# Hypergraph convolution on one core: a second buffer for the incidence, both ends reordered, and in the loop the inverses between the variance's steps, a weighing behind the squares and another order on ScalarE

## The chip, the core and the metric

The kernel runs on one core of a Trainium2 chip. The core has five engines with a queue each: TensorE (PE, matrix products, with its weight loads shown as PEld), VectorE (DVE), ScalarE (ACT), GpSimd (POOL) and SyncE (SP, which here issues all transfers). Each works its own instructions off in order and waits for the others by semaphores. The metric is the device time of one execution in microseconds, the median of three runs.

## The reference, cut to what matters

For each of 128 graphs with 128 nodes and 256 features:

```python
def hypergraph_conv(x, adj, W, b):           # H: 128 x 128 incidence of a graph
    H = (adj != 0);  w = adj[:, 0, :]        # the first row is the edges' weight
    Dn = 1 / (H @ w);  Be = 1 / H.sum(axis=nodes)      # 0 where the sum is 0
    m = Be * (H.T @ (x @ W.T))
    return Dn * (H @ m) + b
h = relu(hypergraph_conv(x, adj, W1, b1))    # 256 -> 512
h = layer_norm(h, gamma, beta)
y = hypergraph_conv(h, adj, W2, b2) + x      # 512 -> 256
out = layernorm(x + y)                       # no gamma, no beta
```

All in float32; the kernel splits the operands of most products into a high and a low part.

## The kernel before

The graphs are worked in 32 groups of four. For one group, S = H B^-1 H^T comes from bfloat16 products in `square_incidence` (L1032): the transposed incidence `inc_t_bf` times `edge_inc`, which is the same matrix weighed with B^-1 in three bfloat16 parts. GpSimd makes the high part (`weigh_high`, L411, the product at L415) and ScalarE the two others (L584), after GpSimd has split the inverse into parts (`split_inverses`, L398). VectorE multiplies S by D^-1 (`scale_at`, L727, at_sb). Then u = x^T A (`make_u`), the hidden layer in four blocks of 128 columns (`hidden`, L1061), whose results ScalarE takes out with ReLU (`h_block`, L527, h_sb), v = h W2 (`second`, L1103), and y = A v (`mix`, L1127). The products of `hidden`, `second` and `mix` are each made three times, high with high, high with low, low with high: ScalarE makes the high parts (h_hi, v_hi, u_hi, at_hi), VectorE and GpSimd the low ones (h_lo, v_lo, u_lo; at_lo). The layer norm of h is applied behind `second`, as a factor per node: ScalarE squares h (L545), GpSimd adds the four blocks of squares (`add_pair`, L423, twice, and `add_squares`, L432), TensorE transposes the sum (`turn_squares`, L1091), VectorE sums it over the columns (`sum_squares`, L757) and makes the variance in four small steps (h_mean, mean_sq, h_raw, h_var, L764 to L779), GpSimd takes the power -1/2 (`h_scale`, L438, h_rstd), and VectorE makes v_sb from it (L787). The layer norm at the end takes mean and variance on VectorE (z_stats, z_mv), the power on GpSimd (`z_scale`, L445 and L448, z_rstd), a shift on VectorE (z_shift, L817), and the result on ScalarE (L599).

The order on each engine is written by hand, as a body per group (`iteration` of each engine) that `over_groups` (L237) runs: groups 0 and 1 as straight code, then a hardware loop over pairs of groups, then the last four straight, with bodies of their own for group 0 (`first_iteration`) and group 31 (`last_iteration`). In the body of group g TensorE does S of group g+1, the sums of group g+2, the hidden layer and `second` of group g, `mix` of group g-1, and transposes the incidence of group g+3. So the incidence of a group (`incidence`, L696) is written by VectorE while two later stages read it: the transposes (L1000) and the sums (L1026). It has one buffer, `inc_bf`, and VectorE waits for both readings of the group before:

```python
wait(dve, inc_turned, g)
wait(dve, sums_done, g)
```

The orders that the change touches, in a body of the loop: on GpSimd xb_sb (L374), h_rstd, xb_sb, the split of the inverse, `weigh_high`, the two additions of squares, `add_squares`, z_var and z_rstd, group_w, at_lo (L387). On VectorE the variance, the incidence, at_sb, two v_sb, the sums (L712), two v_sb, the inverses (L718 to L724), v_lo, h_lo, z_sb, v_lo, h_lo and the rest. On ScalarE h_sb, h_sb, v_hi, h_hi, h_sb, v_hi, h_sb, h_hi, two squares.

## Time and profile before

| | us |
|---|---|
| median of three runs (lowest, highest) | 546.9 (546.65, 547.58) |
| the profiled execution, its own time | 544.63 |
| its span, from first to last instruction | 542.8 |
| busy: TensorE, its weight loads | 529.0, 494.0 |
| busy: VectorE, ScalarE, GpSimd | 442.7, 442.2, 443.7 |
| mean granted TensorE clock, as a share of full speed | 0.994 |

The profile is of one execution. It lists every instruction with start and duration; rows of one engine can overlap by up to 0.1 us, because an instruction begins while the one before it writes its last results. A duration includes time in which an instruction has begun but is blocked. "Idle before" is time in which the engine had nothing to do, with the instruction whose end released it. Names such as h_sb or ps_v are the tiles of the program, read as output <- inputs.

### The profile page before, as it was taken

To read this page: it belongs to the slowest core of one execution; us is meant where nothing else is said; L and a number is where in the kernel's file an instruction comes from. 1 tells how busy PE (TensorE), PEld (TensorE's weight loads), DVE (VectorE), ACT (ScalarE), POOL (GpSimd) and SP (SyncE) were. 2 spreads that over 40 slices of the span, in tenths; PEclk is the share of its full clock that TensorE was granted. 3 is DMA by queue.
4 is the path that set the end of the run, shared out by engine and by line. 5 is a ranking of instruction groups with operands and counts; after the bars stand their busy time and mean duration, and the time that the engine had idled before them with its cause. 6 is when DMAs were issued, how large, how long until landed. Compare 5 with 4: busy or idle time off the path is not lost. (4 is left out here: it accounts for less than half of the span.)

```text
span 542.8 us, 14054 instructions
## 1 busy us (share of the span) xinstructions
PE 529.0 (97%) x4130; PEld 494.0 (91%) x4130; DVE 442.7 (82%) x1050; ACT 442.2 (81%) x816; POOL 443.7 (82%) x487
## 2 busy tenths in 40 slices
PE   8899999999999999999999999999999999999993
PEld 7699999999999999999999999999999999999982
DVE  4667898878889788889878889888888978878886
ACT  4848998888988888889888899888888988887751
POOL 4568888889888888988888988888988888888553
PEclk9989999999999999999999999999999999999998
DMA  8124343234243234244234444324424413323112
GB/s 251 55 79 100 97 118 79 78 114 116 78 116 100 63 108 116 77 116 113 57 101 116 100 93 116 86 71 114 116 77 116 98 65 109 97 74 85 40 39 79
DMA packets 60777, 51.86 MB, mean 96 GB/s; under 512 B 6484, under 2 KB 56408, under 8 KB 60760
## 3 DMA queue, kind: packets, MB, share of 16 engines
q1 hardware_dynamic: 60760, 51.65, 34.8%
q8 instruction: 8, 0.13, 0.1%
q14 instruction: 9, 0.07, 0.0%
HBM read 34.80 MB, written 16.84 MB: 95 GB/s over the span
## 5 line engine op out<-in xcount | busy, mean ns | idle before, releaser
L1122 PE MATMUL ps_v<-w_hi,h_hi 128*128 128x258 f32 x512 | 135.5, 286 | 0.0
L1122 PE MATMUL ps_v<-w_lo,h_hi 128*128 128x256 f32 x512 | 133.1, 283 | 0.0
L532 ACT ACTIVATE h_sb<-hid,b_col 128x512 f32<-128x512 f32 x128 | 87.3, 683 | 48.8 <-PE hid L1082 48.7
L423 POOL TENSOR_TENSOR sq_pair<-h_sq 128x512 f32<-128x512 f32 x63 | 98.6, 1584 | 32.2 <-ACT h_sq L545 32.2
L1122 PE MATMUL ps_v<-w_hi,h_lo 128*128 128x258 f32 x512 | 105.6, 288 | 0.0
L1082 PE MATMUL hid<-u_hi,w_hi 128*128 128x512 f32 x256 | 102.9, 402 | 0.0
L1082 PE MATMUL hid<-u_hi,w_lo 128*128 128x512 f32 x256 | 99.8, 390 | 0.0
L1122 PEld LDWEIGHTS ps_v<-w_hi,h_hi 128*128 128x128 f32 x512 | 98.2, 192 | 0.1
L1122 PEld LDWEIGHTS ps_v<-w_lo,h_hi 128*128 128x128 f32 x512 | 97.0, 189 | 0.0
L599 ACT ACTIVATE out_sb<-z_sb,z_shift,z_rstd 128x256 f32<-128x256 f32 x120 | 62.5, 590 | 36.9 <-DVE z_shift L817 36.9
L751 DVE TENSOR_TENSOR h_lo<-h_sb,h_hi 128x1024 fp32r<-128x1024 f32 x64 | 86.2, 1346 | 4.2 <-ACT h_hi L540 4.1
L374 POOL TENSOR_TENSOR xb_sb<-x_sb,b_half 128x512 f32<-128x512 f32 x64 | 82.8, 1295 | 0.0
L1122 PEld LDWEIGHTS ps_v<-w_hi,h_lo 128*128 128x128 f32 x512 | 79.6, 191 | 0.1
L1082 PE MATMUL hid<-u_lo,w_hi 128*128 128x512 f32 x256 | 78.9, 389 | 0.0
L584 ACT ACTIVATE edge_inc<-inc_t_bf,inv_rest 128x128 bf16<-128x128 bf16 x232 | 70.9, 399 | 0.0
L540 ACT ACTIVATE h_hi<-h_sb 128x1024 fp32r<-128x1024 f32 x64 | 67.4, 1053 | 1.0
L545 ACT ACTIVATE h_sq<-h_sb 128x1024 f32<-128x1024 f32 x64 | 63.8, 1045 | 0.0
L1056 PE MATMUL hid<-at_sb,x_sb 128*128 128x128 f32 x496 | 60.5, 275 | 0.0
L1056 PEld LDWEIGHTS hid<-at_sb,x_sb 128*128 128x128 f32 x496 | 58.1, 192 | 0.0
L1082 PEld LDWEIGHTS hid<-u_lo,w_hi 128*128 128x128 f32 x256 | 48.1, 188 | 10.3 <-DVE u_lo L744 0.2
L787 DVE SCALAR_TENSOR_TENSOR v_sb<-ps_v,h_rstd,t_all 128x256 f32<-128x256 f32 x128 | 55.5, 476 | 1.5 <-issue 0.3
L1082 PEld LDWEIGHTS hid<-u_hi,w_hi 128*128 128x128 f32 x256 | 48.0, 188 | 9.4 <-ACT h_sb L532 0.4
(142 smaller groups left out, 1123.5 us busy)
## 6 DMA issues: line engine op xcount, KB each, us to landing
x_sb<-in_x SPq DMA_DIRECT2D x32, 512.0 KB, 6.1
out<-out_sb SPq DMA_DIRECT2D x30, 512.0 KB, 2.9
adj_sb<-in_adj SPq DMA_DIRECT2D x32, 256.0 KB, 6.1
d_inv_all<-d_inv_rows SPq DMA_DIRECT2D x30, 256.0 KB, 5.2
w_rows<-in_L_gnn_W SPq DMA_DIRECT2D x2, 512.0 KB, 5.5
out<-out_sb SPq DMA_DIRECT2D x3, 256.0 KB, 2.1
d_inv_rows<-d_inv SPq DMA_DIRECT2D x30, 2.0 KB, 1.4
gamma_all<-in_L_gnn_gamma SPq DMA_DIRECT2D x1, 256.0 KB, 6.8
```

What stands on the lines that cost most here:

```text
L374: nc.gpsimd.tensor_tensor(xb_sb[:, p, 2 * q:2 * q + 2], x_sb[:, p, 2 * q:2 * q + 2], b2_half[:, :, :], ALU.add).then_inc(xb_ready, 1)
L423: nc.gpsimd.tensor_tensor(sq_pair[:, i], h_sq[:, 2 * i], h_sq[:, 2 * i + 1], ALU.add).then_inc(pair_ready, 1)
L532: nc.scalar.activation(h_sb[:, hb], ps_hid[hb % 2][:, :], ACT.Relu, bias=b1_col[:, hb:hb + 1]).then_inc(h_ready, 1)
L540: nc.scalar.activation(h_hi[:, two], h_sb[:, two], ACT.Copy).then_inc(h_hi_ready, 1)
L545: nc.scalar.activation(h_sq[:, two], h_sb[:, two], ACT.Square).then_inc(sq_ready, 1)
L584: last = nc.scalar.activation(edge_inc[:, p, part, j], inc_t_bf[:, p, j], ACT.Copy, scale=inv_rest[:, part - 1, j:j + 1])
L599: nc.scalar.activation(out_sb[:, p, b], z_sb[:, b], ACT.Identity, scale=z_rstd[:, p, b:b + 1], bias=z_shift[:, p, b:b + 1]).then_inc(out_r ...
L751: nc.vector.tensor_tensor(h_lo[:, two], h_sb[:, two], h_hi[:, two].bitcast(F32), ALU.subtract).then_inc(h_lo_ready, 1)
L787: nc.vector.scalar_tensor_tensor(v_sb[:, b], ps_v[:, b, 0:d_in], h_rstd[:, b:b + 1], t_all[:, :], ALU.mult, ALU.add).then_inc(v_ready, 1)
L1056: last = nc.tensor.matmul(u_bank(k, off, db)[:, j * P:(j + 1) * P], x_sb[:, p, j, db * P:(db + 1) * P], at_sb[:, p, j], start=True, stop=True)
L1082: last = nc.tensor.matmul(acc[:, :], w[:, db, cols], u[:, db], start=(i == 0), stop=(i == len(terms) - 1))
L1122: last = nc.tensor.matmul(ps_v[:, b, 0:n], h[:, hb, nodes_b], w[:, hb, 0:n], start=(piece == 0 and i == 0), stop=(piece == 2 and i == 1))
```

## The change

1. `inc_bf` gets a second buffer, by the parity of the group. VectorE then waits for the readings of the group before the last one. In group 0 the incidence of group 3 moves from behind the second h_lo to behind at_sb, and on TensorE the sums of group 2 move behind the first ten products of `second` and the transposes of group 3 behind its second block. The sums of group 2 wait for a semaphore of their own, set by the first of ScalarE's two copies.
2. In the loop VectorE does the sums and inverses of group g+2 between the steps of the variance.
3. In the loop GpSimd does `weigh_high` behind `add_squares`.
4. In the loop ScalarE does the third h_sb ahead of the first h_hi, and the fourth ahead of the second v_hi.
5. In group 31 the sums of squares are transposed (into ps_adj) and summed on VectorE, as in the loop, where TensorE had multiplied by a column of ones; and `z_variances` of group 30's second half goes behind v_sb of group 31.

```diff
-        inc_bf = sb("inc_bf", [P, G4, P], BF16)
+        inc_bf = sb("inc_bf", [P, 2, G4, P], BF16)
...
                 if exists(k, off + 2):
                     split_inverses(k, off + 2)
-                    weigh_high(k, off + 2)
                 add_pair(k, off, 0)
                 add_pair(k, off, 1)
                 add_squares(k, off)
+                if exists(k, off + 2):
+                    weigh_high(k, off + 2)
                 z_scale(k, off - 1, (0, 1))
...
                 v_high(k, off - 1, 0)
+                h_block(k, off, 2)
                 h_high(k, off, 0)
-                h_block(k, off, 2)
+                h_block(k, off, 3)
                 v_high(k, off - 1, 1)
-                h_block(k, off, 3)
                 h_high(k, off, 1)
...
             def incidence(k, off):
-                wait(dve, inc_turned, g)
-                wait(dve, sums_done, g)
-                nc.vector.tensor_scalar(inc_bf[:, :, :], adj_sb[:, p], 0.0, None, ALU.not_equal
+                wait(dve, inc_turned, g - 1)
+                wait(dve, sums_done, g - 1)
+                nc.vector.tensor_scalar(inc_bf[:, p], adj_sb[:, p], 0.0, None, ALU.not_equal
...
             def first_iteration(k, off):
                 scale_at(k, off + 1)
+                incidence(k, off + 3)
                 h_low(k, off, 0)
...
                 h_low(k, off, 1)
-                incidence(k, off + 3)
                 read_sums(k, off + 2)
...
             def last_iteration(k, off):
-                h_means(k, off, (0,))
-                h_variances(k, off, (0,))
+                sum_squares(k, off)
+                h_moments(k, off, (0,))
                 z_moments(k, off - 1, 1)
-                z_variances(k, off - 1, 1)
-                h_means(k, off, (1,))
-                h_variances(k, off, (1,))
+                h_moments(k, off, (1,))
                 v_rows(k, off, 0)
                 v_rows(k, off, 1)
+                z_variances(k, off - 1, 1)
                 z_rows(k, off, 0)
                 z_shifts(k, off - 1, (1,))
...
                 sum_squares(k, off - 1)
-                h_means(k, off - 1, (0, 1))
-                h_variances(k, off - 1, (0, 1))
+                h_mean_of(k, off - 1, both)
+                if inverted:
+                    read_sums(k, off + 2)
+                h_mean_square(k, off - 1, both)
+                if inverted:
+                    safe_sums(k, off + 2)
+                h_raw_of(k, off - 1, both)
+                if inverted:
+                    invert(k, off + 2)
+                h_var_of(k, off - 1, both)
                 if exists(k, off + 3):
                     incidence(k, off + 3)
+                if inverted:
+                    invert_degrees(k, off + 2)
                 scale_at(k, off + 1)
                 v_rows(k, off - 1, 0)
-                if exists(k, off + 2):
-                    read_sums(k, off + 2)
                 v_rows(k, off - 1, 1)
-                if exists(k, off + 2):
-                    inverses(k, off + 2)
...
             def turn_squares(k, off):
                 wait(pe, sq_all_ready, g + 1)
+                if not exists(k, off + 1):
+                    wait(pe, at_ready, g + 1)
...
-                sums(k, off + 2)
                 pe.wait_ge(w2_lo_ready, 2)
                 second(k, off, 0, (0, 1))
-                turn_incidence(k, off + 3)
+                sums(k, off + 2)
                 second(k, off, 0, (2,))
                 second(k, off, 1)
+                turn_incidence(k, off + 3)
                 second(k, off, 2)
...
-                sum_last_squares()
+                turn_squares(k, off)
                 second(k, off, 3)
```

What this does to the order of the instructions is best seen in group 1, whose body is that of the loop written out. On GpSimd, from the last step of the split to at_lo, before (edge_inc is `weigh_high`, sq_pair an addition of squares):

```order
L408 TENSOR_TENSOR inv_rest<-inv_rest,inv_bf 128x4
L415 TENSOR_TENSOR edge_inc<-inc_t_bf,inv 128x512
L423 TENSOR_TENSOR sq_pair<-h_sq 128x512 x2
L432 TENSOR_TENSOR sq_all<-sq_pair 128x512
L445 TENSOR_TENSOR z_var<-z_mv,eps 128x4
L448 TENSOR_TENSOR z_rstd<-z_var,minus_half 128x4
L380 COPY group_w<-edge_parts 128x12
L387 TENSOR_TENSOR at_lo<-at_sb,at_hi 128x512
```

and now, where L407 to L449 are the lines that were L406 to L448:

```order
L409 TENSOR_TENSOR inv_rest<-inv_rest,inv_bf 128x4
L424 TENSOR_TENSOR sq_pair<-h_sq 128x512 x2
L433 TENSOR_TENSOR sq_all<-sq_pair 128x512
L416 TENSOR_TENSOR edge_inc<-inc_t_bf,inv 128x512
L446 TENSOR_TENSOR z_var<-z_mv,eps 128x4
L449 TENSOR_TENSOR z_rstd<-z_var,minus_half 128x4
L381 COPY group_w<-edge_parts 128x12
L388 TENSOR_TENSOR at_lo<-at_sb,at_hi 128x512
```

The weighing edge_inc has gone from ahead of the additions sq_pair to behind sq_all, ahead of z_var and z_rstd.

On VectorE, in the same group, from h_mean to d_inv, before:

```order
L764 TENSOR_SCALAR h_mean<-ps_v 128x4
L767 TENSOR_TENSOR mean_sq<-ps_v,h_mean 128x4
L776 SCALAR_TENSOR_TENSOR ps_v<-ps_v,mean_sq 128x4
L779 TENSOR_SCALAR h_var<-ps_v 128x4
L701 TENSOR_SCALAR inc_bf<-adj_sb 128x512
L739 TENSOR_TENSOR at_sb<-ps_adj,d_inv_all 128x512
L787 SCALAR_TENSOR_TENSOR v_sb<-ps_v,h_rstd,t_all 128x256 x2
L712 TENSOR_REDUCE ps_v<-ps_y 128x8
L787 SCALAR_TENSOR_TENSOR v_sb<-ps_v,h_rstd,t_all 128x256 x2
L718 TENSOR_SCALAR safe<-ps_v 128x8
L722 RECIPROCAL inv<-safe 128x8
L724 SCALAR_TENSOR_TENSOR d_inv<-ps_v,inv 128x4
```

and now:

```order
L778 TENSOR_SCALAR h_mean<-ps_v 128x4
L716 TENSOR_REDUCE ps_v<-ps_y 128x8
L784 TENSOR_TENSOR mean_sq<-ps_v,h_mean 128x4
L722 TENSOR_SCALAR safe<-ps_v 128x8
L791 SCALAR_TENSOR_TENSOR ps_v<-ps_v,mean_sq 128x4
L729 RECIPROCAL inv<-safe 128x8
L797 TENSOR_SCALAR h_var<-ps_v 128x4
L705 TENSOR_SCALAR inc_bf<-adj_sb 128x512
L734 SCALAR_TENSOR_TENSOR d_inv<-ps_v,inv 128x4
L754 TENSOR_TENSOR at_sb<-ps_adj,d_inv_all 128x512
L811 SCALAR_TENSOR_TENSOR v_sb<-ps_v,h_rstd,t_all 128x256 x4
L938 TENSOR_TENSOR v_lo<-v_sb,v_hi 128x512
```

The reduction 128x8, safe, inv and d_inv have moved ahead of v_sb, the first three between h_mean and h_var.

On TensorE, in group 0, in the products of `second`, before (inc_bf into ps_adj are the transposes of group 3's incidence):

```order
L1122 MATMUL ps_v<-w_lo,h_hi 128x256
L1122 MATMUL ps_v<-w_hi,h_hi 128x258
L1122 MATMUL ps_v<-w_lo,h_hi 128x256
L1000 MATMUL ps_adj<-ident_bf,inc_bf 128x128 x4
L1122 MATMUL ps_v<-w_hi,h_lo 128x258 x2
L1122 MATMUL ps_v<-w_hi,h_hi 128x258
```

and now (count_w and edge_parts are the sums of group 2, which stood ahead of all products of `second`):

```order
L1148 MATMUL ps_v<-w_lo,h_hi 128x256
L1148 MATMUL ps_v<-w_hi,h_hi 128x258
L1148 MATMUL ps_v<-w_lo,h_hi 128x256
L1059 MATMUL ps_y<-count_w,inc_bf 128x3 x4
L1061 MATMUL ps_y<-edge_parts,inc_t_bf 128x3 x4
L1148 MATMUL ps_v<-w_hi,h_lo 128x258 x2
L1148 MATMUL ps_v<-w_hi,h_hi 128x258
L1148 MATMUL ps_v<-w_lo,h_hi 128x256
```

The transposes left their place between the high and the low products of the first block, and the sums have taken it.

## Rows read from the trace of the kernel before

**Rows 1.** The page, part 1: busy time, share, instructions of each engine.
```profile
PE 529.0 (97%) x4130; PEld 494.0 (91%) x4130; DVE 442.7 (82%) x1050; ACT 442.2 (81%) x816; POOL 443.7 (82%) x487
```

**Rows 2.** The waits of TensorE: us in total, times, longest.
```profile
PE ps_y L1150 <- DVE v_sb L787: 2.3, 1, 2.3
PE ps_adj L1000 <- DVE inc_bf L701: 1.8, 1, 1.8
```

**Rows 3.** The line that transposes sums of squares: ns, first and last start.
```profile
L1091 PE MATMUL ps_v<-ident,sq_all x124: 272/273/273, 33.9 to 516.8; 128*128 128x128 f32 x124
```

**Rows 4.** Timeline of GpSimd: start, us, engine, line, operation, idle before in brackets.
```profile
196.45 1.29 POOL L374 TENSOR_TENSOR xb_sb<-x_sb,b_half 128x512 f32<-128x512 f32 x1
197.70 1.20 POOL L438 TENSOR_TENSOR h_rstd<-h_var,minus_half 128x4 f32<-128x4 f32 x1
...
203.24 1.04 POOL L415 TENSOR_TENSOR edge_inc<-inc_t_bf,inv 128x512 bf16<-128x512 bf16 x1
205.22 3.16 POOL L423 TENSOR_TENSOR sq_pair<-h_sq 128x512 f32<-128x512 f32 x2 [0.94 <-ACT h_sq L545]
...
210.06 1.02 POOL L448 TENSOR_TENSOR z_rstd<-z_var,minus_half 128x4 f32<-128x4 f32 x1
...
213.67 1.20 POOL L438 TENSOR_TENSOR h_rstd<-h_var,minus_half 128x4 f32<-128x4 f32 x1
```

**Rows 5.** Timeline of VectorE in the same stretch.
```profile
196.97 0.16 DVE L779 TENSOR_SCALAR h_var<-ps_v 128x4 f32<-128x4 f32 x1
197.25 0.78 DVE L701 TENSOR_SCALAR inc_bf<-adj_sb 128x512 bf16<-128x512 f32 x1
197.95 1.05 DVE L739 TENSOR_TENSOR at_sb<-ps_adj,d_inv_all 128x512 f32<-128x512 f32 x1
198.94 0.88 DVE L787 SCALAR_TENSOR_TENSOR v_sb<-ps_v,h_rstd,t_all 128x256 f32<-128x256 f32 x2
...
201.11 0.71 DVE L914 TENSOR_TENSOR v_lo<-v_sb,v_hi 128x512 fp32r<-128x512 f32 x1
201.74 1.21 DVE L751 TENSOR_TENSOR h_lo<-h_sb,h_hi 128x1024 fp32r<-128x1024 f32 x1
202.87 0.67 DVE L796 SCALAR_TENSOR_TENSOR z_sb<-xb_sb,ps_y 128x512 f32<-128x512 f32 x1
203.47 1.35 DVE L914 TENSOR_TENSOR v_lo<-v_sb,v_hi 128x512 fp32r<-128x512 f32 x1
204.75 1.21 DVE L751 TENSOR_TENSOR h_lo<-h_sb,h_hi 128x1024 fp32r<-128x1024 f32 x1
```

**Rows 6.** Timeline of ScalarE in the same stretch.
```profile
199.86 0.62 ACT L568 ACTIVATE v_hi<-v_sb 128x512 fp32r<-128x512 f32 x1
200.39 1.04 ACT L540 ACTIVATE h_hi<-h_sb 128x1024 fp32r<-128x1024 f32 x1
201.34 0.67 ACT L532 ACTIVATE h_sb<-hid,b_col 128x512 f32<-128x512 f32 x1
201.91 0.62 ACT L568 ACTIVATE v_hi<-v_sb 128x512 fp32r<-128x512 f32 x1
```

**Rows 7.** Groups by line, GpSimd: the weighing with the inverse's high part.
```profile
L415 POOL TENSOR_TENSOR edge_inc<-inc_t_bf,inv 128x512 bf16<-128x512 bf16 x29 | 36.6, 1261 | 0.0
```

**Rows 8.** VectorE's timeline in group 0; TensorE by stretch: us, busy (count), clock.
```profile
24.60 1.23 DVE L751 TENSOR_TENSOR h_lo<-h_sb,h_hi 128x1024 fp32r<-128x1024 f32 x1 [0.63 <-ACT h_hi L540]
25.74 1.49 DVE L701 TENSOR_SCALAR inc_bf<-adj_sb 128x512 bf16<-128x512 f32 x1
...
27.50:30.90 3.40, 3.40 (x20) 0.50 0.02 1
30.90:34.00 3.10, 3.10 (x28) 1.00 0.59 121
```

**Rows 9.** Timelines of VectorE and GpSimd at the end.
```profile
532.78 1.66 DVE L787 SCALAR_TENSOR_TENSOR v_sb<-ps_v,h_rstd,t_all 128x256 f32<-128x256 f32 x4 [0.31 <-issue]
...
533.49 0.70 POOL L448 TENSOR_TENSOR z_rstd<-z_var,minus_half 128x2 f32<-128x2 f32 x1
```

More of the change, by code:

```diff
@@ L553, in copy_inc_t @@
                     last.then_inc(first_inc_ready, 1)
+                elif isinstance(k, int) and g == 2:
+                    last.then_inc(third_inc_ready, 1)
                 if not in_parts(k, off):
@@ L713, in read_sums, with safe_sums @@
                                         AX.X, ALU.add).then_inc(sums_read, 1)
-            def inverses(k, off):
+            def safe_sums(k, off):
                 g = grp(k, off)
@@ L725, in inverses @@
                                                ALU.is_gt, ALU.mult).then_inc(d_inv_ready, 1)
+            def inverses(k, off):
+                safe_sums(k, off)
+                invert(k, off)
+                invert_degrees(k, off)
             def scale_at(k, off):
@@ L756, in sum_squares, with h_mean_of @@
                 wait(dve, sq_turned, g + 1)
-                nc.vector.tensor_reduce(q_sum, ps_v[:, :, 512 - P:512], AX.X, ALU.add).then_inc(q_summed, 1)
-            def h_means(k, off, halves):
+                nc.vector.tensor_reduce(q_sum, turned_squares(k, off), AX.X, ALU.add).then_inc(q_summed, 1)
+            def h_mean_of(k, off, halves):
                 g, cols, n = grp(k, off), slice(2 * halves[0], 2 * halves[-1] + 2), len(halves)
-                done = 2 * g + halves[-1] + 1
                 wait(dve, v_done, G4 * g + 2 * halves[-1] + 2)
@@ L999, in turn_incidence @@
                 for j in range(G4):
-                    last = nc.tensor.transpose(turned_inc(k, off)[:, j * 64:(j + 1) * 64].bitcast(BF16), inc_bf[:, j],
+                    last = nc.tensor.transpose(turned_inc(k, off)[:, j * 64:(j + 1) * 64].bitcast(BF16), inc_bf[:, off % 2, j],
                                                ident_bf[:, :])
@@ L1007, in sums @@
                     pe.wait_ge(first_inc_ready, 1)
+                elif isinstance(k, int) and g == 2:
+                    pe.wait_ge(third_inc_ready, 1)
                 else:
@@ L1025, in sums @@
                 for j in range(G4):
-                    nc.tensor.matmul(ps_y[:, 3 * j:3 * j + 3], inc_bf[:, j], count_w[:, :], start=True, stop=True)
+                    nc.tensor.matmul(ps_y[:, 3 * j:3 * j + 3], inc_bf[:, off % 2, j], count_w[:, :], start=True, stop=True)
                 for j in range(G4):
@@ L1088, in turn_squares @@
                 wait(pe, sq_all_ready, g + 1)
-                turned = ps_v[:, :, 512 - P:512]
+                if not exists(k, off + 1):
+                    wait(pe, at_ready, g + 1)
+                turned = turned_squares(k, off)
                 for j in range(G4):
                     last = nc.tensor.transpose(turned[:, j], sq_all[:, j * P:(j + 1) * P], ident[:, :])
-                last.then_inc(sq_turned, 1)
-            def sum_last_squares():
-                pe.wait_ge(sq_all_ready, GROUPS)
-                pe.wait_ge(at_ready, GROUPS)
-                for j in range(G4):
-                    last = nc.tensor.matmul(last_q[:, j:j + 1], sq_all[:, j * P:(j + 1) * P], ones_sq[:, 0:1],
-                                            start=True, stop=True)
                 last.then_inc(sq_turned, 1)
```

40 lines of the change are left out of this document (26 added, 14 removed).

## The prediction

> **What bounds the kernel now.** I read the busy shares first. TensorE is busy for 97% of the span, the three other compute engines for 81 to 82% [rows 1]. The list of waits comes next: TensorE's longest waits are 2.3 and 1.8 us, once each [rows 2], and no wait of TensorE there has a count near 30, so it does not wait in the loop over groups of four graphs. The long sums of that list belong to the other engines, and cost nothing as long as TensorE has its operands in time. The view of the line that transposes the sums of squares, once per group, gives the pace: four products in each of 31 groups, the first at 33.9 and the last at 516.8, so a group takes (516.8 - 0.33 - 33.9) / 30 = 16.09 us [rows 3]. Outside the loop TensorE stands still in group 0 and at the end.
>
> A pace set by TensorE holds while every ring of waits through the other engines is shorter than 16.09 us. So I looked for the longest ring. It runs like this, with the start of each step read in the timelines. GpSimd's first addition of squares (205.22) to the next group's h_rstd (213.67): 8.45 us, in which GpSimd stands still only for hops of 0.15 or less [rows 4]. From h_rstd's start (197.70, same place one group earlier) to the first v_sb on VectorE (198.94): 1.24 [rows 4, 5]. From v_sb to ScalarE's v_hi (199.86): 0.92 [rows 5, 6]. From v_hi through h_hi, two h_sb, a second v_hi, a second h_hi and the first square to GpSimd's addition of squares at 205.22: 5.36, in which ScalarE is busy without a break [rows 4, 6]. Sum 8.45 + 1.24 + 0.92 + 5.36 = 15.97 us. The ring has 0.12 us of slack, so TensorE just wins.
>
> **The high part of B^-1 moves into that ring.** Before, GpSimd weighs the incidence with B^-1 (L415, 1.04 us) ahead of the squares, where it then waits 0.94 us for ScalarE's square anyway (in brackets at 205.22) [rows 4]. Now the same instruction stands behind both additions and sq_all, so between 205.22 and 213.67. It costs 1.04 less the 0.04 by which the rows of GpSimd overlap (196.45 + 1.29 against 197.70), that is 1.00: the ring is 16.97. Its cover is gone; behind it wait z_var, z_rstd, group_w, at_lo, xb_sb and then h_rstd, for which v_sb waits.
>
> Part of it comes back. The two additions took 3.16 us, while two that are not disturbed would take 2 x 1.29 - 0.05 = 2.53 (1.29 is xb_sb, the same size and type): 0.63 are lost because h_lo runs on VectorE until 205.96, and the additions get going 0.11 before that [rows 4, 5]. That h_lo was itself late, since v_lo at 203.47 took 1.35 instead of 0.71 while L415 ran [rows 4, 5]. With L415 gone from there, and h_hi behind a second h_sb on ScalarE, I count from the start of the first v_hi: v_hi 0.53, h_sb 0.57, h_hi 1.04, a hop of 0.03, then on VectorE h_lo 1.13, z_sb 0.60, v_lo 0.63 (0.71 less the overlap) and h_lo 1.21 [rows 5, 6]. The second h_lo ends at 5.74 and lets go at 5.63, while the addition is due at 5.36. So 0.27 of waiting remain of the 0.63. The ring is 16.97 - 0.63 + 0.27 = 16.61 us, 0.52 over TensorE's 16.09.
>
> The rows show the blocking: v_lo 1.35 beside 0.71, and inc_bf 0.78 while xb_sb runs [rows 4, 5]. The Trainium skill, "SBUF — State Buffer", section "Who interferes with whom", says that a VectorE instruction with two SBUF inputs, or in a two-port mode, and a GpSimd instruction that reads SBUF exclude each other, whoever starts first; this trace agrees. By the rule the ring is 16.61; were there no such exclusion it would be near 16.16.
>
> Bounds: with no blocking anywhere the ring is 16.97 - 0.63 - 0.18 (h_rstd 1.20 instead of the 1.02 of z_rstd, which is the same power) = 16.16, or +0.07 per group; with the blocking of before in full, +0.88. I take +0.52, since it is built from undisturbed rows and one overlap that the new order forces. L415 runs 29 times [rows 7]; one time goes for the slack and the filling. 28 x 0.52 = **+14.6 us** (2.0 to 24.6).
>
> **VectorE's inverses between the variance's steps, ScalarE's order.** A step of the variance is 0.16 long and the next one starts about 0.28 after it (196.97, 197.25) [rows 5]; read_sums, safe and reciprocal fit largely into such gaps, so h_var is hardly later. I cost this at 0: h_rstd starts when xb_sb lets GpSimd go (197.70), 0.6 after h_var's end [rows 4, 5], and an earlier inv only lets GpSimd split sooner and then idle ahead of the squares. inc_bf is blocked by xb_sb in the group shown (197.25, 0.78) and at_sb follows it: with that, v_sb could not have started before 198.94 either, so the ring's 1.24 holds whichever of the two branches is last. If that cover fails, the loss is inc_bf's blocked time, 0.36 per group at most (0.78 less the 0.42 of an unblocked one in group 0), inside the bound above. On ScalarE the same instructions stand between v_hi(0) and the square, so 5.36 stays [rows 6].
>
> **Group 0: incidence in two buffers.** From 25.50 TensorE waits 1.8 us for the incidence of group 3 [rows 2], which VectorE could not write before group 2's had been transposed and summed, and which it wrote last, at 25.74 for 1.49 us. Then the granted clock is 0.50 for 3.40 us, half of full speed [rows 8]. With the second buffer the incidence stands right behind at_sb, some 5 us earlier, and its load has long landed. The sums of group 2 move behind the first products, which are released by w2_lo in either order; there they lie in the time in which h_lo (24.60 + 1.23 = 25.83) is awaited anyway [rows 8]. So TensorE waits from 25.50 to 25.87 instead of to 27.29: -1.42. At half clock TensorE did 20 instructions in 3.40 us, right after it 28 in 3.10 [rows 8]; at that pace 20 take 2.2, so -1.2 if the clock stays up when TensorE does not stand still for 1.8 us. Sum **-2.6 us** (0 to -3.2). Late next is h_lo, which is in the sum, and then sq_all, done at 29.7 and wanted near 31.
>
> **The end.** The last sums of squares are now four transposes and a reduction on VectorE. The products cost the same. VectorE has a reduction of about 0.6 more ahead of the two variances and two z_mv of 0.34 together less, since they move behind v_sb: +0.27. There they end after the v_sb (532.78 + 1.66, shifted by 0.27) at about 535.0, and z_var and z_rstd on GpSimd (533.21 to 534.19 before, 0.98) end at 536.05, where z_shift would be due at 535.8: +0.25 [rows 9]. Together **+0.5** (0 to +1.0).
>
> **Sum.** 14.6 - 2.6 + 0.5 = +12.5 us. The profiled execution took 544.6 (span 542.8), so it would take 557.1; the median of the three runs is 2.3 above it, 546.9, which gives **559.4 us**.
>
> **Rivals.** A: the ring stays hidden. It needs the ring to shrink by 0.52 against my count, for instance because ScalarE's order lets the squares start earlier or GpSimd's steps overlap more; for it speaks that the ring of before hides although it has 15.97 of 16.09; against it, that even without any blocking I find 16.16. Then only the start and the end count: -2.6 + 0.5 = -2.1, 544.8, faster. This is the other side, one mechanism, and it decides where the ring falls below 16.09. B: the ring is 16.16, so 2.0 - 2.1 = -0.1: 546.8, no difference. C: the blocking stays in full (16.97): 24.6 - 2.1 = +22.5, 569.4. D: the start gains nothing, because the wait for w2_lo and h_lo brings the half clock all the same or because something else is late: 546.9 + 14.6 + 0.5 = 562.0.
>
> **Chances.** Forecast 0.58, A 0.20, B 0.07, C 0.07, D 0.08. The forecast's own range, with the ring between 16.4 and 16.8, is 553 to 565. To hold eight in ten the range goes from A's 544 to 566. A measurement of this kernel tells about 0.2% (1.1 us) from no change. Faster: A and a little of B, 0.22; same: most of B, 0.05; slower: the rest, 0.73.
>
> **What would show it.** Per group, the transposes of squares 16.6 us apart instead of 16.09. Products on TensorE that wait, for h_sb (the third block of the hidden layer) or for v_lo, about 0.5 us per group, with a count near 28. GpSimd without idle time from the first square to h_rstd, but idle some 3 us ahead of the squares. v_hi waiting for v_sb. In group 0 no row at half clock near 28 us and the first transposes of squares near 31. The forecast is wrong if the transposes of squares stay 16.09 apart; its size is wrong if h_lo and the addition of squares no longer overlap.

## The result

The changed kernel takes 561.9 us (median of four runs, 561.71 to 562.3), the kernel before 546.8 beside it on the same chip (544.42 to 547.58). The ratio is 1.030, with a 95% interval of 1.027 to 1.033. It is slower by 15.1 us. The forecast was +12.5 us and 559.4; the direction and the place were right, and the size came together from several terms of which some missed.

The profiled execution of the changed kernel took 561.9 us with a span of 560.1, which is 17.3 more than the span before of 542.8. (The kernel before scatters more than the changed one from run to run, and its profiled execution was 2.3 us below its first median; so the difference of the two traces, 17.3, is larger than that of the medians. The working below is for the traces.)

The page's busy times after:

```profile
PE 536.5 (96%) x4126; PEld 493.9 (88%) x4126; DVE 427.8 (76%) x1051; ACT 437.3 (78%) x816; POOL 408.8 (73%) x487
```

All engines but TensorE have less busy time than before [rows 1]: VectorE 14.9 us less, GpSimd 34.9 less. The kernel is slower all the same. Much of that was time in which instructions had begun and were blocked: the weighing took 1261 ns on average before [rows 7] and takes 1.04 us now, and the second v_lo, which ran beside it, took 1.35 before [rows 5] and takes 0.69 now (both rows stand in the timelines below).

The waits of TensorE after (engine, tile and line, releaser: us in total, times, longest):

```profile
PE ps_y L1059 <- POOL group_w L381: 10.6, 27, 0.4
...
PE hid L1115 <- ACT h_sb L534: 1.3, 1, 1.3
...
PE ps_v L1148 <- DVE w_lo L914: 1.0, 1, 1.0
...
PE ps_v L1148 <- DVE h_lo L766: 0.2, 1, 0.2
```

Where before no wait had a count near 30 [rows 2], now one comes 27 times. The wait of 1.8 us for inc_bf in group 0 is gone. The line that transposes the sums of squares, after (duration in ns, first and last start):

```profile
L1126 PE MATMUL ps_v<-ident,sq_all x124: 272/273/273, 30.8 to 534.5; 128*128 128x128 f32 x124
```

Read as in the prediction, a group takes (534.5 - 0.33 - 30.8) / 30 = 16.78 us, against 16.09 [rows 3]. With these two ends the 17.3 us fall into three parts. The start: 30.8 against 33.9, -3.1. The loop: 503.7 from the first row to the last against 482.9, +20.8, which is 0.69 for each of 30 steps. The end, from the last of these rows to the end of the span: 25.6 against 26.0, -0.4. So the start paid what it was to pay, the end cost nothing, and the loop lost more than forecast.

The ring of waits in the changed kernel, first GpSimd (start, us, engine, line, operation; idle before in brackets):

```profile
218.86 1.20 POOL L439 TENSOR_TENSOR h_rstd<-h_var,minus_half 128x4 f32<-128x4 f32 x1
...
226.44 3.04 POOL L424 TENSOR_TENSOR sq_pair<-h_sq 128x512 f32<-128x512 f32 x2 [3.71 <-ACT h_sq L547]
229.56 1.29 POOL L433 TENSOR_TENSOR sq_all<-sq_pair 128x512 f32<-128x512 f32 x1
230.80 1.04 POOL L416 TENSOR_TENSOR edge_inc<-inc_t_bf,inv 128x512 bf16<-128x512 bf16 x1
...
232.15 1.02 POOL L449 TENSOR_TENSOR z_rstd<-z_var,minus_half 128x4 f32<-128x4 f32 x1
233.13 0.19 POOL L381 COPY group_w<-edge_parts 128x12 bf16 x1
...
235.76 1.21 POOL L439 TENSOR_TENSOR h_rstd<-h_var,minus_half 128x4 f32<-128x4 f32 x1
```

GpSimd stands still for 3.71 us ahead of the squares and not at all between them and the next h_rstd: edge_inc, 1.04 us, lies in the second of these stretches, where it counts, while the first stretch would have taken it three times over. VectorE's timeline in the same group:

```profile
220.22 1.66 DVE L811 SCALAR_TENSOR_TENSOR v_sb<-ps_v,h_rstd,t_all 128x256 f32<-128x256 f32 x4
221.99 0.69 DVE L938 TENSOR_TENSOR v_lo<-v_sb,v_hi 128x512 fp32r<-128x512 f32 x1
223.50 1.23 DVE L766 TENSOR_TENSOR h_lo<-h_sb,h_hi 128x1024 fp32r<-128x1024 f32 x1 [0.82 <-ACT h_hi L542]
...
225.25 0.69 DVE L938 TENSOR_TENSOR v_lo<-v_sb,v_hi 128x512 fp32r<-128x512 f32 x1
225.85 1.22 DVE L766 TENSOR_TENSOR h_lo<-h_sb,h_hi 128x1024 fp32r<-128x1024 f32 x1
```

ScalarE's timeline:

```profile
221.22 0.63 ACT L572 ACTIVATE v_hi<-v_sb 128x512 fp32r<-128x512 f32 x1 [0.71 <-DVE v_sb L811]
221.76 0.67 ACT L534 ACTIVATE h_sb<-hid,b_col 128x512 f32<-128x512 f32 x1
222.33 1.05 ACT L542 ACTIVATE h_hi<-h_sb 128x1024 fp32r<-128x1024 f32 x1
```

The stretches of the ring are h_rstd to v_sb 1.36 (218.86, 220.22), v_sb to v_hi 1.00, v_hi to the addition of squares 5.22 (221.22, 226.44), and on to the next h_rstd 9.32 (235.76): 16.90 us. In the next group they sum to 16.73 (the two bodies of the hardware loop differ by some 0.1 in two hops), so 16.81 on average. Much of the blocking is still there: the second h_lo ends at 225.85 + 1.22 = 227.07, 0.63 after the additions begin, and they take 3.04 us where the prediction counts 2.53 for an undisturbed pair.

TensorE meets all this at the sums, whose operand group_w is copied by GpSimd behind z_rstd:

```profile
233.47 0.24 PE L1059 MATMUL ps_y<-count_w,inc_bf 128*128 128x3 bf16 x4 [0.35 <-POOL group_w L381]
```

Group 0 went as forecast, but for the size. TensorE's timeline there:

```profile
25.26 0.24 PE L1061 MATMUL ps_y<-edge_parts,inc_t_bf 128*128 128x3 bf16 x4
25.70 0.51 PE L1148 MATMUL ps_v<-w_hi,h_lo 128*128 128x258 f32 x2 [0.20 <-DVE h_lo L766]
```

And the stretches (us, busy and count, granted clock, share of the DMA engines, GB/s):

```profile
24.50:27.50 3.00, 2.80 (x30) 1.00 0.03 1
27.50:30.80 3.30, 3.30 (x32) 1.00 0.34 25
```

TensorE waits 0.20 us for h_lo where it waited 1.8 for the incidence [rows 2], and the granted clock is 1.00 (2.4 GHz) from 27.50 on, where it was 0.50 (1.2 GHz) for 3.40 us [rows 8]. A wait of 1.0 us for w_lo at 23.85 comes before, and the clock stays up through it.

### The profile page after: what moved, and what is told of

Its sections match the earlier page's. It is cut to its first block and busy times, and to the rows that moved or that the text cites. A ratio compares the mean times of both kernels' runs of the same rounds, so it can differ in the third digit from the quotient of the medians.

```text
span 560.1 us, 14035 instructions
## 1 busy us (share of the span) xinstructions
PE 536.5 (96%) x4126; PEld 493.9 (88%) x4126; DVE 427.8 (76%) x1051; ACT 437.3 (78%) x816; POOL 408.8 (73%) x487
## 5 line engine op out<-in xcount | busy, mean ns | idle before, releaser
L424 POOL TENSOR_TENSOR sq_pair<-h_sq 128x512 f32<-128x512 f32 x63 | 94.8, 1524 | 115.5 <-ACT h_sq L547 115.5
L766 DVE TENSOR_TENSOR h_lo<-h_sb,h_hi 128x1024 fp32r<-128x1024 f32 x64 | 79.1, 1235 | 26.7 <-ACT h_hi L542 26.7
L841 DVE SCALAR_TENSOR_TENSOR z_shift<-z_mv,z_rstd 128x4 f32<-128x4 f32 (+1 forms) x32 | 6.3, 197 | 79.6 <-POOL z_rstd L449 79.6
```

The costliest lines, as they stand in the source:

```text
L424: nc.gpsimd.tensor_tensor(sq_pair[:, i], h_sq[:, 2 * i], h_sq[:, 2 * i + 1], ALU.add).then_inc(pair_ready, 1)
L766: nc.vector.tensor_tensor(h_lo[:, two], h_sb[:, two], h_hi[:, two].bitcast(F32), ALU.subtract).then_inc(h_lo_ready, 1)
L841: nc.vector.scalar_tensor_tensor(z_shift[:, p, cols], z_mv[:, p, cols, 0], -1.0, z_rstd[:, p, cols], ALU.mult, ALU.mult).then_inc(z_shift_ ...
```

## The experiments

Each ratio is to runs of the kernel before beside it on the same chip: 544.2 us in the first set (weighing back, weighing alone, group_w early, start alone), 544.5 in the second (group_w and a copy, three copies, the two old orders), 544.7 in the third (the two kernels with one copy, and the last with three). The changed kernel itself was run only beside the 546.8 of the section above. "Pace" is the distance of the sums' transposes from group to group, worked out as above.

**The weighing back in its place.**

```diff
                     split_inverses(k, off + 2)
+                    weigh_high(k, off + 2)
...
                 add_squares(k, off)
-                if exists(k, off + 2):
-                    weigh_high(k, off + 2)
```

> The changed kernel with one thing undone: in the loop GpSimd weighs with B^-1's high part ahead of the additions of squares again. Theory (the ring): the ring falls back below 16.09 us, the transposes of squares are 16.09 us apart, TensorE waits for nothing in the loop, and only the gain of group 0 and the small loss at the end are left: 2 us less than the kernel before, 543 to 546. Rival 1 (VectorE's or ScalarE's new order costs in the loop): the distance stays over 16.3 and the time over 552. Rival 2 (the two buffers and group 0 cost): slower than before although the distance is 16.09.

Measured 541.5 us (541.36 to 543.15, ten runs), before beside it 544.2 (fifteen runs), ratio 0.996 (0.994 to 0.998). The line of the transposes:

```profile
L1125 PE MATMUL ps_v<-ident,sq_all x124: 272/273/273, 30.9 to 514.0; 128*128 128x128 f32 x124
```

And GpSimd's timeline:

```profile
198.79 1.04 POOL L416 TENSOR_TENSOR edge_inc<-inc_t_bf,inv 128x512 bf16<-128x512 bf16 x1
202.63 3.04 POOL L424 TENSOR_TENSOR sq_pair<-h_sq 128x512 f32<-128x512 f32 x2 [2.80 <-ACT h_sq L546]
```

Pace (514.0 - 0.33 - 30.9) / 30 = 16.09. Without the move of this one instruction per group nothing of the slowdown is left: the remaining change is 2.7 us faster than before, where about 2 were expected. Here edge_inc lies ahead of a stand-still of 2.80 us.

**The weighing moved, and nothing else.** On the kernel before:

```diff
                     split_inverses(k, off + 2)
-                    weigh_high(k, off + 2)
...
                 add_squares(k, off)
+                if exists(k, off + 2):
+                    weigh_high(k, off + 2)
```

> The kernel before with one thing of the change: weigh_high behind add_squares in the loop. Theory: the ring of before is 15.97, it gains 1.00, loses the 0.63 of blocking, and 0.10 of blocking comes back, since with ScalarE's old order the second h_hi and not the chain on VectorE decides when the second h_lo ends; with 0.1 more for a hop that the changed kernel's trace shows at v_hi it is 16.5 to 16.6 us, against 16.81 in the changed kernel. 28 x 0.45 = +12.6: 559 (557 to 561). Rival (all parts of the change are needed for the loss, as the inverses early or ScalarE's order make the ring): within 2 us of the kernel before.

Measured 558.6 us (557.87 to 558.88), ratio 1.027 (1.024 to 1.029), +14.4. The line of the transposes, in this kernel:

```profile
L1092 PE MATMUL ps_v<-ident,sq_all x124: 272/273/273, 33.7 to 529.6; 128*128 128x128 f32 x124
```

Its wait of TensorE with a count near 30:

```profile
PE ps_y L1140 <- DVE v_lo L915: 5.5, 27, 0.3
```

GpSimd's additions in its timeline:

```profile
209.67 2.63 POOL L423 TENSOR_TENSOR sq_pair<-h_sq 128x512 f32<-128x512 f32 x2 [1.93 <-ACT h_sq L546]
```

Pace 16.52, +0.43 per group, inside the 16.5 to 16.6 expected; the difference of the medians, 14.4, is more than the 12.6 expected, that of the spans of the two traces is 13.3 (556.1 against 542.8). The additions now take 2.63 us instead of 3.16 [rows 4], hardly blocked: so +1.00 for the weighing less 0.55 for the blocking, on average over the loop. Here TensorE's wait is for v_lo, as the prediction had it; in the whole change it is for group_w.

**group_w early.** That wait had not been foreseen, and suggested a shorter way: the copy of 0.19 us goes ahead of the additions, where GpSimd idles.

```diff
+                if exists(k, off + 3):
+                    edge_columns(k, off + 3)
                 add_pair(k, off, 0)
...
-                if exists(k, off + 3):
-                    edge_columns(k, off + 3)
```

> The changed kernel, with GpSimd's copy group_w moved from behind z_rstd to ahead of the additions of squares, where GpSimd idles. In the changed kernel TensorE's sums wait for group_w, 10.6 us in all. Theory (the ring runs through h_rstd and v_sb, and the wait at the sums is only where the delay shows): the copy leaves the ring, 0.15 us per group, and the wait of TensorE moves to h_sb or v_lo: 28 x 0.15 = 4 us less, 557 to 560. Rival (the wait for group_w is itself the loss): the 10.6 us go, 551 or less.

Measured 573.1 us (572.66 to 575.93; the profiled execution is the 575.93), ratio 1.053 (1.050 to 1.056): 11 us above the changed kernel's 561.9, outside both expectations. TensorE's wait in the loop:

```profile
PE hid L1115 <- ACT h_sb L534: 23.5, 29, 1.2
```

The group of z_shift (busy us, mean ns, idle before):

```profile
L841 DVE SCALAR_TENSOR_TENSOR z_shift<-z_mv,z_rstd 128x4 f32<-128x4 f32 (+1 forms) x32 | 36.6, 1144 | 80.0 <-POOL z_rstd L449 80.0
```

GpSimd's timeline at one z_shift, and the h_rstd after it:

```profile
222.60 1.28 POOL L388 TENSOR_TENSOR at_lo<-at_sb,at_hi 128x512 fp32r<-128x512 f32 x1
...
225.51 1.21 POOL L439 TENSOR_TENSOR h_rstd<-h_var,minus_half 128x4 f32<-128x4 f32 x1 [0.38 <-DVE h_var L797]
```

VectorE's:

```profile
222.67 1.24 DVE L841 SCALAR_TENSOR_TENSOR z_shift<-z_mv,z_rstd 128x4 f32<-128x4 f32 x1 [2.69 <-POOL z_rstd L449]
```

z_shift, 128x4, takes 1144 ns on average where it took 197. It begins 0.07 us after at_lo, which now follows z_rstd at once, and ends when at_lo is done. Behind it VectorE's variance is late, and h_rstd, which began straight behind xb_sb in the changed kernel, now stands 0.38 us for h_var: the ring has got longer by another way, through z_shift. ScalarE's h_sb is late too, as TensorE's wait shows. That the 0.19 us of the copy had been what let z_shift through is what the next kernel tests.

**group_w early, and a copy of its size left in its place.** As the kernel just told, with a copy of 128x12 into a spare tile where group_w stood; the lines show the old place against the changed kernel.

```diff
                 if exists(k, off + 3):
-                    edge_columns(k, off + 3)
+                    nc.gpsimd.tensor_copy(spare[:, :], edge_parts[:, bass.ds(3 * graph0(k, off + 3), 3 * G4)])
```

> The changed kernel with group_w made early, ahead of the additions of squares, and a copy of the same size into an unused tile left where group_w stood. In the experiment before, the early group_w alone cost 12 us, and its trace has z_shift on VectorE at 1.24 instead of 0.16 us, blocked by at_lo, which then followed z_rstd at once. Theory: the copy keeps open the 0.15 us in which z_shift gets in, z_shift is 0.16 again, and the ring is the changed kernel's 16.81, since only the place of the wait moves from the sums to h_sb or v_lo: within 2 us of the changed kernel, +14 to +17 on the kernel before. Rival 1 (TensorE's wait for group_w was the loss): 10 us less than the changed kernel. Rival 2 (early group_w is bad in itself): as slow as with group_w alone, +29.

Measured 564.5 us (564.2 to 564.62), ratio 1.037 (1.034 to 1.040). The group of z_shift in this kernel:

```profile
L844 DVE SCALAR_TENSOR_TENSOR z_shift<-z_mv,z_rstd 128x4 f32<-128x4 f32 (+1 forms) x32 | 6.3, 197 | 81.7 <-POOL z_rstd L450 81.6
```

TensorE's waits in the loop:

```profile
PE hid L1118 <- ACT h_sb L537: 3.5, 13, 1.4
PE ps_y L1168 <- DVE v_lo L941: 2.8, 14, 0.2
```

z_shift is back at 197 ns, and 8.6 of the 11.2 us are with it, so the place left empty was the cause of most of the 573. The remaining 2.6 over the changed kernel are more than the 2 expected, and the +20.0 on the kernel before is outside the +14 to +17; that rest was not followed. TensorE no longer waits for group_w at all; yet the kernel is not faster: beside it on the same chip the changed kernel with VectorE's old order, told below, took 561.8, which is also the changed kernel's own time. The wait has gone to the hidden layer and v_lo. So the wait for group_w was where the ring's delay showed, and not its cause.

**Three small copies on the ring, nothing else.** The kernel before, with three copies of 128x12 on GpSimd behind add_squares.

```diff
                 add_squares(k, off)
+                if exists(k, off + 3):
+                    for i in range(3):
+                        nc.gpsimd.tensor_copy(spare[:, i], edge_parts[:, 3 * G4 * i:3 * G4 * (i + 1)])
```

> The kernel before with three copies of 12 columns (0.2 us each, 0.15 from start to start) into an unused tile on GpSimd behind add_squares, nothing else. GpSimd is busy for 82% and idles 2 us per group elsewhere. Theory: the ring of before has 0.12 us of slack or less; 0.45 more in it gives 16.42 to 16.52 us per group, so 27 x 0.33 to 0.43 = +9 to +12 us. Rival (the loop has slack of its own, and what costs in the change is that the weighing is late for TensorE): within 1 us of the kernel before.

Measured 555.6 us (553.82 to 555.81), before beside it 544.5, ratio 1.021 (1.018 to 1.024), +11.0. The line of the transposes:

```profile
L1095 PE MATMUL ps_v<-ident,sq_all x124: 271/273/273, 32.2 to 526.0; 128*128 128x128 f32 x124
```

GpSimd's timeline at the copies:

```profile
211.92 0.45 POOL L519 COPY spare<-edge_parts 128x12 bf16<-128x12 bf16 x3
212.33 0.20 POOL L446 TENSOR_TENSOR z_var<-z_mv,eps 128x4 f32<-128x4 f32 x1
```

The copies hold GpSimd for 0.41 us (211.92 to 212.33), and h_rstd to h_rstd is 16.50 over the middle of the loop instead of 16.10. Work of 0.41 us cost 0.40: the slack of 0.12 does not show up. That was the first sign that it was not there.

**ScalarE in its old order.** The changed kernel with h_sb, v_hi and h_hi as before.

```diff
                 v_high(k, off - 1, 0)
-                h_block(k, off, 2)
                 h_high(k, off, 0)
-                h_block(k, off, 3)
+                h_block(k, off, 2)
                 v_high(k, off - 1, 1)
+                h_block(k, off, 3)
                 h_high(k, off, 1)
```

> The changed kernel with ScalarE's old order in the loop (h_hi ahead of the third h_sb, second v_hi ahead of the fourth). Theory: the first h_hi is out one h_sb sooner, so the chain h_lo, z_sb, v_lo, h_lo on VectorE ends sooner and blocks the addition of squares less (0.10 instead of 0.27 to 0.48): 16.55 us per group instead of 16.81, 7 us less than the changed kernel, +7 to +10 on the kernel before. Rival (the order of VectorE makes the difference between 16.55 and 16.81): as the changed kernel.

Measured 555.3 us (555.24 to 556.63), ratio 1.021 (1.018 to 1.024). The line of the transposes:

```profile
L1126 PE MATMUL ps_v<-ident,sq_all x124: 272/273/273, 31.1 to 527.8; 128*128 128x128 f32 x124
```

In the timelines, ScalarE's first v_hi of a group:

```profile
218.62 0.64 ACT L572 ACTIVATE v_hi<-v_sb 128x512 fp32r<-128x512 f32 x1 [0.60 <-DVE v_sb L811]
```

VectorE's second h_lo after it:

```profile
222.99 1.22 DVE L766 TENSOR_TENSOR h_lo<-h_sb,h_hi 128x1024 fp32r<-128x1024 f32 x1 [0.24 <-ACT h_hi L542]
```

And GpSimd's additions:

```profile
223.99 2.65 POOL L424 TENSOR_TENSOR sq_pair<-h_sq 128x512 f32<-128x512 f32 x2 [3.85 <-ACT h_sq L547]
```

Pace 16.55, so 0.23 less per group than in the changed kernel. From the first v_hi to the end of the second h_lo it is 222.99 + 1.22 - 218.62 = 5.59 us, against 227.07 - 221.22 = 5.85 in the changed kernel. The additions begin 0.15 later after v_hi (5.37 instead of 5.22) and take 0.39 less (2.65 instead of 3.04). ScalarE's new order, priced at nothing, costs 0.24 us per group once the ring sets the pace: it puts the first h_hi behind one more h_sb, and VectorE's chain with it into the additions. The 0.15 has its own rows. In this kernel the second h_hi follows the h_sb that it reads:

```profile
221.19 0.68 ACT L534 ACTIVATE h_sb<-hid,b_col 128x512 f32<-128x512 f32 x1
221.90 1.06 ACT L542 ACTIVATE h_hi<-h_sb 128x1024 fp32r<-128x1024 f32 x1
```

From start to start that is 0.71, where in the changed kernel an h_sb is followed by an h_hi that does not read it after 0.57 (221.76, 222.33). The expected 7 us less came out as 6.5 (561.8 of the next kernel less 555.3).

**VectorE in its old order.** The changed kernel with the reduction, safe, the reciprocal and d_inv between and behind the v_sb, as before.

```diff
                 sum_squares(k, off - 1)
-                h_mean_of(k, off - 1, both)
-                if inverted:
-                    read_sums(k, off + 2)
...
+                h_moments(k, off - 1, (0, 1))
                 if exists(k, off + 3):
                     incidence(k, off + 3)
...
                 v_rows(k, off - 1, 0)
+                if exists(k, off + 2):
+                    read_sums(k, off + 2)
                 v_rows(k, off - 1, 1)
+                if exists(k, off + 2):
+                    inverses(k, off + 2)
```

> The changed kernel with VectorE's old order in the loop (sums between the v_sb, inverses behind them). Theory: v_sb starts when h_rstd is done in either order, so the ring is the changed kernel's; with the inverses ahead of v_lo, v_lo is 0.5 us later, which TensorE may see: 16.8 to 16.9, within 3 us of the changed kernel. Rival (VectorE's order is what makes it 0.26 slower than the weighing alone): 16.55, 7 us less.

Measured 561.8 us (561.59 to 562.86), ratio 1.032 (1.029 to 1.036). The line of the transposes, in this kernel:

```profile
L1117 PE MATMUL ps_v<-ident,sq_all x124: 272/273/273, 30.8 to 534.1; 128*128 128x128 f32 x124
```

TensorE's wait in the loop:

```profile
PE ps_y L1156 <- DVE v_lo L938: 9.7, 28, 0.5
```

Pace 16.77 against 16.78: VectorE's order changes nothing in the time. It does change the place of TensorE's wait, from the sums' group_w to v_lo: 9.7 us in 28 waits, 0.5 at most, which are the wait, the count and the size that the prediction had named.

**The start alone.** The kernel before, with the incidence in two buffers and group 0's new order, and with the orders of the rest of the loop and of the end as before:

```diff
-                wait(dve, inc_turned, g)
-                wait(dve, sums_done, g)
+                wait(dve, inc_turned, g - 1)
+                wait(dve, sums_done, g - 1)
...
             def first_iteration(k, off):
                 scale_at(k, off + 1)
+                incidence(k, off + 3)
                 h_low(k, off, 0)
...
                 h_low(k, off, 1)
-                incidence(k, off + 3)
...
-                sums(k, off + 2)
...
                 second(k, off, 0, (0, 1))
-                turn_incidence(k, off + 3)
+                sums(k, off + 2)
...
                 second(k, off, 1)
+                turn_incidence(k, off + 3)
```

> The kernel before with only the two incidence buffers and the new order in group 0 (loop and end as before). Theory: the wait of 1.8 us and the half clock behind it in group 0 go; the transposes of squares begin near 30.9 instead of 33.9; 2.6 us less than the kernel before. Rival: the time is given back within the loop, as a later group waits that much longer, or at the end: no difference.

Measured 541.3 us (541.1 to 541.49), ratio 0.995 (0.993 to 0.997), -2.9. The line of the transposes:

```profile
L1121 PE MATMUL ps_v<-ident,sq_all x124: 272/273/273, 30.9 to 513.6; 128*128 128x128 f32 x124
```

Span 539.6, 3.2 below that of before. It is the fastest kernel here, beside the first experiment (541.5, span 539.7), which has everything but the move of the weighing. These two differ by 0.2 us: the loop's other reorderings and the new end together bring nothing.

**How much slack a ring has.** Three kernels answer the question that the three copies left. The first is the start alone with one such copy behind add_squares:

```diff
                 add_squares(k, off)
+                if exists(k, off + 3):
+                    for i in range(1):
+                        nc.gpsimd.tensor_copy(spare[:, i], edge_parts[:, 3 * G4 * i:3 * G4 * (i + 1)])
```

> The kernel before with the start of the change (e4_start_alone), and one copy of 128x12 more on GpSimd behind add_squares; such a copy takes 0.15 us from the start of one to the start of the next. The prediction took the ring of the kernel before to have 0.12 us of slack: then the copy costs 28 x 0.03 = 0.8 us and the pace is 16.12. Theory now: the ring of the kernel before had no slack at all, since two groups in a row, of 15.95 and 16.25 us, are 16.10 on average, TensorE's own pace, and ScalarE's and GpSimd's stretches of it carry no idle time. Then the copy counts in full: 28 x 0.15 = +4.2 us over e4_start_alone (541.3 there), 545.5, at a pace of 16.25.

Measured 545.9 us (545.41 to 546.28), ratio 1.002 (1.000 to 1.004), 4.5 over the start alone (4.0 when each is taken against the kernel before of its own set; 4.2 was expected). The line of the transposes:

```profile
L1125 PE MATMUL ps_v<-ident,sq_all x124: 271/273/273, 31.0 to 518.2; 128*128 128x128 f32 x124
```

Pace 16.23, h_rstd to h_rstd 16.25 over the middle of the loop: a copy of 0.15 us cost 0.15. This ring has next to no slack; the table below shows 0.04 of idle time at most, ahead of v_hi. The second has the copy in the first experiment's kernel, whose ring should have had some:

> The changed kernel with the weighing ahead of the squares again (e1_weigh_back), and the same one copy behind add_squares. Here the stretches of the ring add up to 1.32 + 0.95 + 5.22 + 8.32 = 15.81 us when ScalarE's is counted as in the changed kernel, where nothing in it waits, so 0.27 us of slack: the copy of 0.15 us costs nothing, 541.5 and 16.09. If the sum over two groups is no measure of the slack, it costs up to 4 us as in e9.

Measured 543.4 us (542.65 to 544.01), ratio 0.997 (0.995 to 1.000), 1.9 over the first experiment (1.4 with each against its own set), and a pace of 16.14: neither nothing nor the full 4. With three copies (range(3) in the same lines):

> As e10_back_one_copy with three copies, 0.41 to 0.45 us together: 0.14 to 0.18 over the slack of 0.27, so 28 times that, +4 to +5 us over e1_weigh_back (541.5), pace 16.23 to 16.27. Without slack it would be +11, as in e6_three_copies; if the ring is further below TensorE's pace than counted, 0.

Measured 550.3 us (549.98 to 550.49), ratio 1.011 (1.007 to 1.014), 8.8 over the first experiment (8.3 with each against its own set), where 4 to 5 were expected. The line of the transposes with one copy:

```profile
L1129 PE MATMUL ps_v<-ident,sq_all x124: 271/272/273, 31.1 to 515.7; 128*128 128x128 f32 x124
```

With three:

```profile
L1129 PE MATMUL ps_v<-ident,sq_all x124: 271/272/273, 31.2 to 522.9; 128*128 128x128 f32 x124
```

Pace 16.14 and 16.38. The slack was overestimated once more, and the stretches say how. They are means over 22 groups in the middle of each trace, worked out from the starts in the timelines:

| | h_rstd to v_sb | to v_hi | to the addition | to h_rstd | sum | the two additions |
|---|---|---|---|---|---|---|
| before | 1.30 | 0.97 | 5.37 | 8.47 | 16.10 | 3.19 |
| start alone | 1.30 | 1.00 | 5.36 | 8.44 | 16.10 | 3.16 |
| start, one copy | 1.30 | 0.96 | 5.37 | 8.62 | 16.25 | 3.21 |
| changed | 1.33 | 0.95 | 5.22 | 9.31 | 16.81 | 3.03 |
| weighing back | 1.32 | 1.01 | 5.44 | 8.32 | 16.09 | 3.04 |
| weighing alone | 1.30 | 0.96 | 5.37 | 8.92 | 16.55 | 2.64 |
| ScalarE old | 1.33 | 0.95 | 5.37 | 8.93 | 16.58 | 2.64 |
| back, one copy | 1.33 | 0.95 | 5.23 | 8.62 | 16.12 | 3.20 |
| back, three copies | 1.32 | 0.95 | 5.22 | 8.89 | 16.39 | 3.20 |

With the weighing back, 0.21 of idle time stands in v_hi to the addition (5.44, which is 5.23 where nothing waits) and 0.05 ahead of v_hi. When the copy fills it, the additions grow from 3.04 to 3.20; they then begin 0.21 sooner after v_hi, while h_lo is still running. So 0.27 - 0.16 = 0.11 of slack was real: one copy of 0.15 leaves +0.04, three of 0.41 leave +0.30, and 16.12 and 16.39 less 16.09 are 0.03 and 0.30.

## Why the prediction came out as it did

**What bounds.** Right in the main: before, TensorE has no wait in the loop, and the ring through h_rstd, v_sb, v_hi, the squares and GpSimd's queue is the next thing. Wrong in its slack. The prediction summed one group, 197.70 to 213.67, and got 15.97 [rows 4]. But the groups alternate. Further rows of the kernel before:

```profile
189.18 3.24 POOL L423 TENSOR_TENSOR sq_pair<-h_sq 128x512 f32<-128x512 f32 x2 [0.25 <-ACT h_sq L545]
...
221.40 3.24 POOL L423 TENSOR_TENSOR sq_pair<-h_sq 128x512 f32<-128x512 f32 x2 [0.25 <-ACT h_sq L545]
...
229.92 1.21 POOL L438 TENSOR_TENSOR h_rstd<-h_var,minus_half 128x4 f32<-128x4 f32 x1
```

The next h_rstd comes after 229.92 - 213.67 = 16.25, and the mean of both is 16.11, TensorE's pace. A closed ring whose stretches are measured from start to start always sums to the period; what it says of slack is only in the idle time inside the stretches, and there was next to none (in the table, the start alone has 0.04 more ahead of v_hi than the kernels whose pace the ring sets). This step, "0.12 us of slack, so TensorE just wins", failed, and a copy of 0.15 us on the ring that cost 0.15 shows it.

**The weighing, +1.00.** Right: with the weighing alone moved the stretch that holds it grows by 8.92 - 8.47 = 0.45, which is 1.00 less the 0.55 by which the additions shrink.

**The blocking, -0.63 + 0.27.** The mechanism was right and its size off: against the undisturbed 2.53 the additions had lost 0.66 on average before and lose 0.50 now, where 0.27 was forecast. In the whole change the additions took 3.03 instead of 3.19, so -0.16 instead of -0.36; their start came 0.15 earlier, which gives -0.31, against the -0.36 forecast. The remaining 0.05 is in the chain from v_hi to the end of the second h_lo: counted 5.74, measured 5.85, because h_lo starts 0.12 after h_hi's end and not 0.03 (h_hi 222.33 + 1.05 = 223.38, h_lo 223.50). So of the 0.19 that each group lost beyond the forecast (16.81 - 16.10 against 0.52), 0.12 is the slack, and 0.05 this chain; 0.02 is in hops that I did not follow.

**ScalarE's order, 0.** Failed. The prediction used the new order in the blocking but did not price it against the old: it gains 0.15 at the squares, where the prediction said that 5.36 stays, and loses 0.39 in the additions, +0.24 per group. With the old order the ring would have been 16.58, close to the forecast 16.61. In one set of runs the change without it cost 10.8 us, and with it (and VectorE's old order, which makes no difference) 17.3.

**VectorE's order, 0.** Right, 561.8 against 561.9.

**Start, -2.6.** Right in the mechanism, by 0.3 to 0.6 too small: -2.9 between medians, -3.1 to -3.2 between traces. **End, +0.5.** Missed by 0.4 to 0.9: the end costs nothing (25.6 us from the last transposes of the loop, before 26.0).

**The sum.** Between traces: the loop +20.8 for +14.6, the start -3.1 for -2.6, the end -0.4 for +0.5, together +17.3 for +12.5. Two things make the forecast look nearer than its working was, and both are luck: the misses of start and end, 1.4 together, offset part of the 6.2 that the loop term was short; and three of the four runs of the kernel before gave 546.65 to 547.58, while its 43 later runs have medians of 544.2 to 544.7, beside which 561.9 is 17.2 to 17.7 slower and not 15.1. What the prediction said would show it did so with two exceptions: GpSimd idle 3 us ahead of the squares (3.71), none behind them, v_hi waiting for v_sb, no half clock, transposes at 31. One exception is the distance of the transposes, 16.78 and not 16.6. The other is the place of TensorE's wait, which was the sums' for group_w (0.4, 27 times) and not v_lo or h_sb; those it becomes when VectorE's order or group_w's place is changed. Of the rivals, A and B ask for a ring of 16.16 or less, which the pace of 16.78 excludes. D names 562.0, which is the measured time, but by no gain at the start, and that gain was -3.1. C asks for the whole blocking and a ring of 16.97: the additions lost 0.50 and not 0.66, so it does not hold as told, but the measured ring of 16.81 lies as near to it as to the forecast's 16.61.

**Open.** The kernel before scatters by more than 3 us from run to run (542.6 to 546.3 in the fifteen runs of the first set) and the start alone by 0.4. The recorded runs show that this goes with TensorE's mean granted clock. In the first set the six runs at 0.997 took 542.6 to 543.2, the seven at 0.993 or 0.994 took 544.1 to 544.6, the one at 0.991 took 545.4 and the one at 0.988 took 546.3; the other two sets give the same order. One stretch of 3.40 us at half clock, as in rows 8, is 0.5 x 3.40 / 542.8 = 0.003 of that mean. So an estimate from these numbers is that the runs differ by such stretches, and that the half clock of group 0 was absent in the fastest; no trace of those runs was kept. Against those fastest runs the start alone (541.3) gains 1.4, as much as the prediction gave to the wait without the clock. The start alone has runs at 0.992 and at 0.997 too, without a difference in time; in its trace, at 0.992, the half clock lies in the last 9 us, where TensorE is mostly idle.

## What to carry to other kernels

An engine that idles ahead of a step and never behind it has a free side and a side on which each microsecond counts, whatever its busy share: work belongs ahead of the operand it waits for, and moving 1.04 us across it cost 0.43 us per group here by itself, and 0.69 together with ScalarE's new order. Read the slack of a ring from the idle time inside it, over as many groups as the loop has bodies, and never from its sum over one group; and expect part of it to be eaten by VectorE and GpSimd blocking each other as they are pushed together. Where a ring sets the pace, several operands are late together, and the wait listed for TensorE names only one of them: removing it (group_w) moved it to others.

## What the runs showed of the hardware

A tiny instruction can be blocked for as long as a large one of another engine runs. z_shift, 128x4, took 197 ns, and 1144 ns when a GpSimd instruction with 128x512 began 0.07 us before it; 0.19 us of a small copy ahead of the large instruction restored it. The Trainium skill, "SBUF — State Buffer", section "Who interferes with whom", calls what VectorE and GpSimd share an exclusive lock, and this trace agrees: 1.24 us beside an at_lo of 1.28. Here at_lo had begun first and z_shift was the one that stood; with the copy ahead of at_lo z_shift came first. So an instruction that looks like ballast in a queue can be what lets another engine through.

A stand-still of 1.0 us in group 0 left TensorE's granted clock at 1.00, where before one of 1.8 us was followed by 3.40 us at 0.50 [rows 8]. The two kernels differ in what TensorE does ahead of it too, so that the length of the one wait decided is not shown.
